# Down products with the tokens on the partitions, and no transposes of their result

## The diff under test

`down` swaps its operands. For each block of 128 tokens the block of `act` is now the stationary operand and the 128x128 down weights are the moving one, so that a slot issues four products of 128 columns where it had one of 512, and the sum lies in PSUM as [tokens, features]. The copy to `yT` on ScalarE and the transposes of `yT` on TensorE are gone. `finish` on VectorE reads the sum from PSUM, multiplies by the gate and adds the residual in one instruction. In the last batch the first two blocks of tokens add up in `bank_y` and the last two in `bank_h`, each with its own signal at its end. The fillers load 128 columns where they loaded 64. Nearly all ticks of `AT` differ a little; the lines of the steps that the change touches are shown.

```diff
-    "keep_warm": [52, 93, 93, 93, 111, 111, 125, 125, 125, 133],
+    "keep_warm": [107, 114, 89, 114, 139, 0, 128, 118, 128, 139],
-    "down": [233, 377, 387, 400, 456, 482, 505, 514, 522, 581, 590, 599, 653, 662, 690, 699, 716, 725, 807, 816, 825, 833, 857, 866, 874, 883, 892, 956, 965, 1001, 1028, 1037, 1045, 1054, 1063, 1071],
-    "y": [533, 736, 928, 1082, 1086],
-    "yT": [607, 761, 1023, 1087, 1091],
-    "finish": [614, 788, 1031, 1092, 1095],
+    "down": [218, 364, 388, 401, 457, 483, 506, 515, 524, 583, 592, 628, 637, 646, 688, 697, 715, 724, 788, 811, 820, 828, 852, 861, 870, 879, 902, 952, 961, 970, 1020, 1029, 1038, 1047, 1056, 1064],
+    "finish": [535, 735, 932, 1071, 1075],
...
-        filler = sb("filler", [P, FILL])
+        filler = sb("filler", [P, P])
...
-        yT = sb("yT", [P, S])
...
-        y_ready, yT_done, ot_ready, out_done = sem("y_ready"), sem("yT_done"), sem("ot_ready"), sem("out_done")
+        y_half = sem("y_half")
+        ot_ready = sem("ot_ready")
+        out_done = sem("out_done")
...
+        def out_bank(v):
+            return bank_h if v == len(OUTS) - 1 else bank_y
...
-            def evac_y(v):
-                b, j0, j1 = OUTS[v]
-                act_e.wait_ge(down_done, KB * (b + 1))
-                if v == 0:
-                    act_e.wait_ge(gates_tanh, 2)
-                if v:
-                    act_e.wait_ge(yT_done, b)
-                t = slice(j0 * P, j1 * P)
-                act_e.activation(yT[:, t], bank_y[:, t], ACT.Copy, scale=gates_t[:, 1:2]).then_inc(y_ready, 1)
...
             def finish(v):
                 b, j0, j1 = OUTS[v]
-                dve.wait_ge(yT_done, v + 1)
                 if b >= 2:
                     dve.wait_ge(out_done, 16 * (b - 1))
-                dve.tensor_tensor(ot[:, b % 2, j0:j1], side_y(v)[:, j0 * H:j1 * H].rearrange("p (j h) -> p j h", h=H),
-                                  xt[:, b, j0:j1], ALU.add).then_inc(ot_ready, 1)
+                if v == 0:
+                    dve.wait_ge(gates_tanh, 2)
+                if v == NB - 1:
+                    dve.wait_ge(y_half, 1)
+                else:
+                    dve.wait_ge(down_done, KB * (b + 1))
+                dve.scalar_tensor_tensor(ot[:, b % 2, j0:j1], out_bank(v)[:, j0 * H:j1 * H].rearrange("p (j h) -> p j h", h=H),
+                                         gates_t[:, 1:2], xt[:, b, j0:j1], ALU.mult, ALU.add).then_inc(ot_ready, 1)
...
-                    pe.matmul(bank_g[0][0:FILL, 0:FILL], filler[:], filler[:], start=True, stop=True)
+                    pe.matmul(bank_g[0][:, 0:FILL], filler[:], filler[:, 0:FILL], start=True, stop=True)
...
             def down(d):
+
                 b, k = place(d)
                 first, last = d % KB == 0, d % KB == KB - 1
+                if d == 0:
+                    pe.wait_ge(w_down_in, 48)
                 if first:
                     free("y")
-                if d == 0:
-                    pe.wait_ge(w_down_in, 48)
-                if d not in SPLIT:
-                    if k:
-                        pe.wait_ge(act_scaled, scaled_before(d))
-                    else:
-                        pe.wait_ge(act_ready, d + 1)
-                    pe.matmul(bank_y[:], w_raw[:, k, 2], act[:, d % RING], start=first, stop=last).then_inc(down_done, 1)
+                if first and b == NB - 1:
+                    free("h")
+                if k:
+                    pe.wait_ge(act_scaled, scaled_before(d))
                 else:
-                    n = splits_before(d)
-                    pe.wait_ge(al_ready, n + 1)
-                    three(bank_y[:], k, 2, ah[:, n % 2], al[:, n % 2], first, last).then_inc(down_done, 1)
-                reader["y"] = (y_ready, b + 1)
-
-            def transpose_y(v):
-                _, j0, j1 = OUTS[v]
-                bank = "th"[v == len(OUTS) - 1]
-                pe.wait_ge(y_ready, v + 1)
-                free(bank)
-                for j in range(j0, j1):
-                    last = pe.transpose(side_y(v)[:, j * H:(j + 1) * H], yT[:, j * P:(j + 1) * P], ident[:])
-                last.then_inc(yT_done, 1)
-                reader[bank] = (ot_ready, v + 1)
```

More of the change, by code:

```diff
@@ L43 @@
 AT = {
-    "keep_warm": [52, 93, 93, 93, 111, 111, 125, 125, 125, 133],
[L45 to L55, removed]
+    "keep_warm": [107, 114, 89, 114, 139, 0, 128, 118, 128, 139],
+    "ctxT_pe": [53, 75, 113],
@@ L56 @@
+    "ctxT": [58, 79, 129],
+    "stats1": [37, 50, 63, 174, 376],
+    "rstd1": [44, 58, 75, 194, 412],
+    "gates": [73],
+    "T1": [44, 49, 93, 244, 451],
+    "xnT": [55, 59, 100, 251, 461],
+    "h": [61, 66, 106, 263, 475],
+    "gelu": [68, 74, 114],
+    "silu_set": [246],
+    "aT_pe": [72, 78, 117],
     "aT": [77, 83, 131],
[L57 to L60, removed]
+    "attend": [82, 88, 138, 313, 560],
@@ L61 @@
+    "residual": [88, 99, 149, 330, 573],
+    "stats2": [94, 105, 157, 344, 581],
+    "rstd2": [101, 115, 170, 357, 594],
     "norm2_dve": [112, 126],
[L62 to L83, removed]
@@ L84 @@
-    "scale": [0, 342, 374, 386, 417, 429, 441, 454, 466, 466, 522, 534, 554, 566, 607, 620, 632, 644, 644, 751, 764, 783, 796, 827, 839, 852, 864, 923, 935, 955, 967, 998, 1010, 1023, 1035, 1035],
+    "T2": [127, 132, 214, 396, 684],
+    "x_hi": [133, 136, 220, 403, 690],
+    "x_lo": [138, 141, 237, 412, 696],
+    "norm1": [None, None, None, 225, 430],
+    "square": [None, None, None, 273, 485],
+    "z": [None, None, None, 280, 515],
+    "tanh": [None, None, None, 291, 522],
+    "a": [None, None, None, 303, 548],
@@ new lines @@
+    "norm2": [None, None, 187, 375, 615],
+    "small": [131],
+    "small_dve": [185],
+    "gk_lo": [136],
+    "w_hi": [123, 126, 139, 167, 170, 173, 263, 266, 280],
+    "w_lo": [137, 144, 151, 187, 211, 218, 269, 276, 286],
+    "logits_pe": [177, 291, 466, 706],
+    "logits": [203, 305, 490, 720],
+    "router": [188, 207, 209, 224, 228, 230, 232, 236, 243, 245, 248, 250, 255, 263, 266, 268, 302, 309, 312, 315, 319, 326, 328, 337, 355, 362, 370, 373, 387, 398, 418, 441, 478, 493, 496, 499, 507, 514, 521, 546, 566, 592, 595, 623, 643, 660, 663, 673, 717, 723, 725, 728, 732, 734, 742, 773, 776, 778, 793, 796, 800, 808, 816, 823],
@@ new lines @@
+    "combT_pe": [271, 456, 683, 837],
+    "combT": [278, 459, 686, 852],
+    "gate_up": [149, 163, 186, 200, 227, 249, 277, 300, 322, 336, 350, 373, 410, 424, 437, 492, 533, 546, 569, 601, 615, 655, 669, 733, 746, 760, 774, 797, 838, 888, 910, 924, 938, 979, 992, 1006],
+    "silu": [162, 176, 205, 210, 241, 258, 286, 308, 331, 345, 359, 391, 419, 466, 471, 501, 541, 555, 578, 610, 630, 664, 695, 742, 755, 769, 783, 806, 847, 897, 919, 933, 947, 987, 1001, 1015],
+    "mul": [168, 190, 211, 217, 269, 286, 293, 320, 338, 356, 400, 406, 426, 472, 501, 508, 554, 567, 596, 617, 637, 702, 708, 748, 762, 779, 810, 817, 854, 904, 926, 940, 954, 994, 1008, 1022],
@@ L85 @@
+    "scale": [0, 342, 374, 387, 400, 429, 442, 454, 467, 467, 522, 535, 555, 611, 624, 636, 649, 662, 662, 749, 762, 782, 794, 824, 837, 849, 862, 916, 928, 948, 961, 991, 1003, 1016, 1028, 1028],
     "ah": [None, None, None, None, None, None, None, None, None, None, None, None, None, None, None, None, None, None, None, None, None, None, None, None, None, None, None, None, None, None, None, None, None, None, None, None],
     "al": [None, None, None, None, None, None, None, None, None, None, None, None, None, None, None, None, None, None, None, None, None, None, None, None, None, None, None, None, None, None, None, None, None, None, None, None],
-    "down": [233, 377, 387, 400, 456, 482, 505, 514, 522, 581, 590, 599, 653, 662, 690, 699, 716, 725, 807, 816, 825, 833, 857, 866, 874, 883, 892, 956, 965, 1001, 1028, 1037, 1045, 1054, 1063, 1071],
@@ L291, in side_h @@
             return bank_u[1] if u == 1 else bank_h
-        def side_y(v):
-            return bank_h if v == len(OUTS) - 1 else bank_t
         x_v = x.rearrange("b (p j) h -> b p j h", j=J)
@@ L581, in _ @@
                     evac_combT(b)
-                for v in now("y", t):
-                    evac_y(v)
                 for k in now("w_hi", t):
@@ L913, in down @@
                 first, last = d % KB == 0, d % KB == KB - 1
+                if d == 0:
+                    pe.wait_ge(w_down_in, 48)
                 if first:
                     free("y")
-                if d == 0:
-                    pe.wait_ge(w_down_in, 48)
-                if d not in SPLIT:
-                    if k:
-                        pe.wait_ge(act_scaled, scaled_before(d))
-                    else:
-                        pe.wait_ge(act_ready, d + 1)
-                    pe.matmul(bank_y[:], w_raw[:, k, 2], act[:, d % RING], start=first, stop=last).then_inc(down_done, 1)
-                else:
-                    n = splits_before(d)
-                    pe.wait_ge(al_ready, n + 1)
```

(29 more changed lines are left out.)

## What the kernel has to compute

```python
x = x + jnp.tanh(g_xattn[0]) * _L0_xattn_ref(_layernorm(x, axis=-1), ctx_1024, ctx_1024)
...
# inside the second block; combine holds each token's weight of each expert
inter = jax.nn.silu(g) * u
y_e = jnp.einsum('enm,emh->enh', inter, w_down)
y = jnp.einsum('ne,enh->nh', combine, y_e)
shared = jnp.dot(jax.nn.silu(jnp.dot(x, sw_gate)) * jnp.dot(x, sw_up), sw_down)
...
x = x + jnp.tanh(g_ffn[0]) * _L0_ffn_ref(_layernorm(x, axis=-1), ...)
```

## The kernel as it stood

| what | value |
| --- | --- |
| time, median of 2 runs | 116.85 us (116.0 to 117.7) |
| time of the profiled execution | 117.02 us |
| its span in the profile | 115.3 us |
| TensorE matmul busy | 108.8 us, 94% of the span |
| TensorE matmul busy from 32 to 80 us | 48.0 us of 48 |
| TensorE weight load busy | 74.5 us, 65% |
| VectorE / ScalarE / GpSimd busy | 68.9 / 48.6 / 61.3 us |
| down products (L923) busy | 34.7 us in 72 records |
| granted TensorE clock | 1.00 in every window |

### One profiled run, no edit

The page is one execution under the profiler, slowest core; times in us unless marked ns, Lnnn a source line. Parts: engine busy times, 40 slices in busy tenths (PEclk is TensorE's granted clock), DMA queues, the critical chain, the costliest instruction groups (busy, mean ns, idle before and its releaser), DMA issues.

```text
span 115.3 us, 1745 instructions
## 1 busy us (share of the span) xinstructions
PE 108.8 (94%) x490; PEld 74.5 (65%) x490; DVE 68.9 (60%) x266; ACT 48.6 (42%) x110; POOL 61.3 (53%) x81
## 2 busy tenths in 40 slices
PE   6989999898999999999999999999998999999980
PEld 6777798654887568764876855687653277576420
DVE  0789688698999993349877643849932015334102
ACT  2642986968634646543520734164203026242020
POOL 3455548904307987935769920026617976329400
PEclk9999999999999999999999999999999999999999
DMA  2879920000059770028990200069970389810202
GB/s 85 184 163 218 305 88 3 0 3 0 11 171 211 184 154 19 11 84 220 230 189 6 91 0 16 7 186 232 212 176 20 105 241 169 186 32 0 91 0 91
DMA packets 13006, 12.67 MB, mean 110 GB/s; under 512 B 5649, under 2 KB 8133, under 8 KB 12997
## 3 DMA queue, kind: packets, MB, share of 16 engines
q1 hardware_dynamic: 12080, 12.39, 44.2%
q10 hardware_dynamic: 917, 0.18, 0.8%
HBM read 11.38 MB, written 1.18 MB: 109 GB/s over the span
## 4 chain that ended last, share of the span: by engine, by line
PE 46%; issue 18%; POOL 15%; DVE 11%; ACT 4%; DMA 3%; ACTq 1%; POOLq 0%
PE bank_y L923 14%; POOL act L412 12%; PE bank_g L884 4%; PE bank_u L885 4%; PE bank_u L884 4%; PE bank_g L886 4%; PE bank_u L886 4%; PE bank_g L885 4%; DMA ctx_sb<-in_ctx_dram 3%; DVE act L747 2%; PE bank_h L860 2%; POOL w_lo L401 1%; DVE stats L604 1%; ACT xn L479 1%; PE bank_h L837 1%
## 5 line engine op out<-in xcount | busy, mean ns | idle before, releaser
L412 POOL TENSOR_TENSOR act<-act,cb 128x512 f32<-128x512 f32 x32 | 40.4, 1288 | 30.1 <-DMA cb<-combine_weights 30.1
L747 DVE TENSOR_TENSOR act<-sg,bank_u 128x512 f32<-128x512 f32 x36 | 24.2, 682 | 23.0 <-PE bank_u L886 15.9
L530 ACT ACTIVATE sg<-bank_g 128x512 f32<-128x512 f32 x36 | 21.3, 594 | 34.4 <-PE bank_g L886 34.3
L923 PE MATMUL bank_y<-act,w_raw 128*128 128x512 f32 x72 | 34.7, 601 | 0.6 <-POOL act L412 0.3
L923 PEld LDWEIGHTS bank_y<-act,w_raw 128*128 128x128 f32 x72 | 12.8, 190 | 13.7 <-issue 7.2
L884 PE MATMUL bank_g<-xh,w_lo 128*128 128x512 f32 (+1 forms) x37 | 18.9, 512 | 0.8 <-POOL w_lo L401 0.5
L885 PE MATMUL bank_u<-xh,w_hi 128*128 128x512 f32 (+1 forms) x37 | 14.4, 390 | 0.0
L884 PE MATMUL bank_u<-xh,w_lo 128*128 128x512 f32 (+1 forms) x37 | 14.4, 389 | 0.0
L886 PE MATMUL bank_g<-xl,w_hi 128*128 128x512 f32 (+1 forms) x37 | 14.4, 389 | 0.0
L886 PE MATMUL bank_u<-xl,w_hi 128*128 128x512 f32 (+1 forms) x37 | 14.4, 389 | 0.0
L885 PE MATMUL bank_g<-xh,w_hi 128*128 128x512 f32 (+1 forms) x37 | 14.4, 388 | 0.0
(11 more groups left out here) (121 smaller groups left out, 131.0 us busy)
## 6 DMA issues: line engine op xcount, KB each, us to landing
cb<-combine_weights SPq DMA_DIRECT2D x8, 512.0 KB, 8.2
cb<-combine_weights SPq DMA_DIRECT2D x16, 128.0 KB, 3.0
cb<-combine_weights SPq DMA_DIRECT2D x8, 256.0 KB, 4.1
xt<-in_x_dram SPq DMA_DIRECT2D x3, 256.0 KB, 4.1
out_dram<-ot SPq DMA_DIRECT2D x3, 256.0 KB, 2.1
w_raw<-in_L_ffn_w_gate_dram SPq DMA_DIRECT2D x4, 128.0 KB, 5.4
w_raw<-in_L_ffn_w_up_dram SPq DMA_DIRECT2D x4, 128.0 KB, 4.6
w_raw<-in_L_ffn_w_down_dram SPq DMA_DIRECT2D x2, 256.0 KB, 4.0
```

The lines of the kernel that those rows point to most:

```text
L412: pool.tensor_tensor(act[:, d % RING], act[:, d % RING], cb[:, b % 2, k - 1], ALU.mult).then_inc(act_scaled, 1)
L530: act_e.activation(sg[:, i % 3], bank_g[i % 2][:], ACT.Silu).then_inc(sg_ready, 1)
L747: dve.tensor_tensor(act[:, i % RING], sg[:, i % 3], bank_u[i % 2][:], ALU.mult).then_inc(act_ready, 1)
L923: pe.matmul(bank_y[:], w_raw[:, k, 2], act[:, d % RING], start=first, stop=last).then_inc(down_done, 1)
```

## Timing with the edit

Slower: a run takes 5.9% more time than it did.

The changed kernel took 125.03 us (median of 11 runs, 122.72 to 128.26) where the kernel before took 116.70 us (median of 10, 115.61 to 120.25). The ratio is 1.059 with a 95% interval of 1.053 to 1.065; it leaves out, for each kernel, the runs more than 1.5% above its fastest, so it is smaller than the ratio of the two medians (1.071). No run of the changed kernel came under 122.7 us. Forecast were 115.5 us and a range up to 117.4 us.

A forecast was written before the change was run, and what follows sets the result against it. TensorE was taken to bound the kernel, its matmuls busy 94% of the span; 116.85 + 1.3 (down products) - 1.3 (transposes of y) - 1.3 (tail) gave about 115.5 us, range 113.6 to 117.4 us.

The forecast's parts named there:

- The step that failed: Fillers, in the middle of the kernel: their wider load costs nothing, as a record takes 0.11 us there anyway.
- The down products: In the middle: a new slot costs 0.90 us against 0.86 us, weight loads hidden; 36 slots cost 1.3 us more.
- The tail: Behind the last down product: one VectorE step of about 0.45 us replaces copy, transposes and addition, 1.3 us less.
- The sum without the fillers: Whole kernel: 1.3 us more for down products, 1.3 less for transposes of y, 1.3 less at end; about 115.5 us.
- The half microsecond that the prediction left to the new order: Whole kernel: a new order of the work moves the time by half a microsecond either way.
- The way to a slower kernel that was named: Down products: unhidden `act` loads, 0.14 us a record, 40 us not 31, about 124 us; chance 0.11 for over 2% slower.

## Looking back

### Why the prediction was wrong

**The main cause.** The kernel became slower because of its fillers, the products in front of and among the first work whose result nobody reads. They had loaded 64 columns into the array and streamed 64 through it; they now loaded 128 and streamed 64. With them TensorE stayed at its lower level, 1.2 GHz, until about 27.7 us of the span. That this edit alone does it was shown in both directions: put into the old kernel alone, it took that from 118.5 to 126.2 us, and taken out of the changed kernel alone, it brought the time from 1.059 to 0.994 of the old kernel's (125.0 us, and 117.3 us in the later runs, in which the old kernel had 118.5 us). Fillers that load 128 and also stream 128 columns gave 117.4 us in the changed kernel, so it is the wide load together with the short stream behind it, not the wide load alone, that left the level low. Why this pair of widths does so is open. A small part has another cause: in the old kernel with wide fillers the second of the 36 expert slots (slot 1) starts 9.5 us late, in the changed kernel 10.7 us, so about 1.3 us are left for the new order of the work and the new places of the fillers.

The Trainium skill, "TensorE: Matmul & The Clock Gate", section "What's actually happening", says that "the default state is throttled, and activity releases the throttle". The traces agree that the level starts low and rises only with TensorE at work: with fillers that load and stream 128 columns it rose before 6.5 us. Being at work was not enough, though: in the changed kernel TensorE worked from 1.1 us on with short pauses, and the level rose at about 27.7 us. The same page, section "LDWEIGHTS (loading the stationary operand)", says that a load's time goes with its columns. The fillers agree: at the lower level a record took 0.21 us (30 from 1.10 to 7.56 us) with 128 loaded columns and 0.11 us (28 from 1.04 to 4.21 us) with 64, both with 64 streamed.

**The step that failed.** The prediction said that the fillers' wider load costs nothing, since a record takes 0.11 us anyway. Both halves of that were wrong. The 0.11 us is what a record with 128 loaded columns takes at the higher level, as in the attend product (attention weights times context). The old fillers took 0.11 us as well, but at the lower level and with half the columns, so the two figures agreed by chance. A wide filler at the lower level took twice that, so the first transposes of x started at 7.56 instead of 4.21 us. And the fillers were priced by their own length only, though their purpose is what they do to the clock behind them. That was the larger part: slot 1 was 10.7 us late, of which 3.35 us were there when the transposes started, and 7.4 us came between them and slot 1, at the lower level. In an execution with narrow fillers, in which the fillers ended as early as 4.5 us and the level still stayed low until 24.1 us, slot 1 came 8.2 us late. The exact split of the 10.7 us remains open, as an early start also moves the time of the rise (with six wide fillers in front instead of fourteen the level rose at about 20 us, and the kernel took 121.5 us). Behind slot 1, 2.4 us came back.

**What hid it.** The granted clock, a column of the profile, was read as TensorE's rate. It says 1.00 throughout the first 28 us of the changed kernel, in which the same attend records took 1.06 us that took 0.61 us in the kernel before.

**The down products: right.** The prediction priced a slot of eight records of 128 columns from the attend product at 0.112 us each, 0.90 us where the old slot took 0.86 us, on the ground that the weight loads stay hidden behind the products. The trace has the records 0.112 us apart, 5.4 us for the last six slots against 5.17 us, so the loads add no more than the prediction allowed.

**The tail: right.** It was to shrink by 1.3 us. The last product's records end at 120.78 us (0.45 us for the last four behind 120.33 us) and the last VectorE step at 121.35 us, so 0.57 us lie between them, where the copy, the transposes and the addition took 1.81 us: 1.2 us less.

**The sum without the fillers: right.** It said that the longer down products and the transposes that go even out, and that 1.3 us of the tail remain. With fillers of 128 loaded and 128 streamed columns at the same ticks in both, the old kernel took 118.8 us and the changed one 117.5 us, a gain of 1.4 us by the medians. The parts hold too: in the traces of these two the last down product ends 0.2 us earlier, and 1.2 us come off behind it. The half microsecond that the prediction left to the new order holds at the higher level (slot 1 at 18.20 us against 18.01 us); at the lower level it was exceeded by the 1.3 us named above.

**The way to a slower kernel that was named: right time, wrong mechanism.** The prediction gave about 124 us if the weight loads of the down products were not hidden and a record took 0.14 us. That the time came near it is chance: the records were 0.112 us apart, and with narrow fillers the changed kernel, with the same loads, took 117.3 us.

### What to carry to other kernels

A filler product is priced by what it does to the clock, not by its own microseconds; when a change touches fillers, compare the distance between the starts of one unchanged product early in both traces before anything else. Of the shapes tried here, fillers of 128 loaded and 128 streamed columns kept all 24 runs below 119.6 us, 64 and 64 most runs (8 of 12 in the changed kernel), and 128 before 64 none of 19. Fillers of 128 and 128 have a price of their own: in the old kernel slot 1 started 1.6 us later with them, and the time rose by 2%. A gain of 1.4 us, here nearly all at the end of the kernel, is easily lost to a start that costs 8 us. So a change of the fillers and a change of the products are better tried apart.

### What the runs showed of the hardware that was not expected

- TensorE stayed at its lower level for over 20 us though its matmuls were busy nearly all the time: in the changed kernel 4.00 of 4.00 us from 16 to 20 us and again from 20 to 24 us, with the rise at about 27.7 us, once 256- and 512-column products had begun. With six wide fillers in front it rose at about 20 us, before those products. Busy time does not tell whether the level will rise.
- The granted clock in the profile's windows does not show this lower level; the distance between record starts does (0.43 against 0.23 us for a 512-column record of the gate and up products).
- The level is not the same in every execution of one kernel. With narrow fillers the changed kernel had four of 12 runs at 120.7 to 123.0 us, and a trace of one of them (122.6 us) shows the lower level until 24.1 us, though its fillers are those with which the old kernel's profile shows the higher level from about 4.4 us on. The old kernel itself had four of 19 and three of 13 runs at 121.5 us or more, the others below 120 us; whether these are the same thing no trace shows. What decides it was not tried. With fillers of 128 loaded and 128 streamed columns, no run of either kernel, 24 in all, was above 119.6 us.
- A float32 record with a 128-column weight load of its own costs 0.11 us at the higher level whether it streams 77 columns (four in 0.61 us, the last one's 0.28 us among them) or 128.
